# Norm-weight operations on GpSimd moved from the first attention slot to the first part

### What does this kernel compute?

```python
def absmean(W):
    gamma = jnp.mean(jnp.abs(W)) + 1e-6
    Ws = W / gamma
    return jnp.sign(Ws) * jnp.minimum(jnp.round(jnp.abs(Ws)), 1.0)
...
x = x + xattn(_layernorm(x), ctx, W_attn, b_attn, W_proj, b_proj)   # causal softmax attention, context keys in front
...
h = jnp.einsum('btd,hd->bth', _layernorm(x), absmean(W_fc))
h = layernorm(gelu(h), ln_w, ln_b)
x = x + jnp.einsum('bth,dh->btd', h, absmean(W_out))
```

### Which lines change?

The call of `norm_weights()` moves from the first slot to just before the slots. The sum that it starts from moves too: its matmul from the output bias to behind the one for the thresholds (`mean_weights`), its reduction and scaling on VectorE from the output bias into `thresholds`, its squares on GpSimd to before the last `token_deviations`, and the loads of `ln_w` and `ln_b` to before the third load of tokens. The values' matmul that reuses the bank now waits until both the thresholds' scaling and the reduction have read it (`gam_read` 2 where it was 1). The sum has other columns of the same PSUM bank.

```diff
-        LNW = ps[:, 6, D:D + HJ]
+        LNW = ps[:, 6, D + HJ:D + 2 * HJ]
...
+            sp.dma_start(lnw[:, :], ln_w.rearrange("(p j) -> p j", j=HJ)).then_inc(small_ld, 16)
+            sp.dma_start(lnb[:, :], ln_b.rearrange("(p j) -> p j", j=HJ)).then_inc(small_ld, 16)
             load_x(2)
...
             def load_late():
-                sp.dma_start(lnw[:, :], ln_w.rearrange("(p j) -> p j", j=HJ)).then_inc(small_ld, 16)
-                sp.dma_start(lnb[:, :], ln_b.rearrange("(p j) -> p j", j=HJ)).then_inc(small_ld, 16)
...
             context_values(0)
+            pool.wait_ge(small_ld, 32)
+            pool.tensor_tensor(lnx[:, 6, :], lnw[:, :], lnw[:, :], ALU.mult).then_inc(ln_own, 1)
             token_deviations(3)
...
-            pool.wait_ge(small_ld, 32)
-            pool.tensor_tensor(lnx[:, 6, :], lnw[:, :], lnw[:, :], ALU.mult).then_inc(ln_own, 1)
             context_values(1)
...
                 if g == 0:
-                    norm_weights()
                     pool.wait_ge(wt_read, 2 * KD)
...
+            norm_weights()
             for i in range(NG // 2 - 1):
...
             def thresholds():
                 dve.wait_ge(gam_full, 1)
+                dve.tensor_reduce(span[:, 3:4], LNW, AX.X, ALU.add).then_inc(gam_read, 1)
                 dve.tensor_scalar(gam[:, 2:4], GAM, TERN_EPS, 0.5, ALU.add, ALU.mult).then_inc(gam_read, 1)
-                dve.wait_ge(gam_read, 1)
+                dve.wait_ge(gam_read, 2)
                 dve.tensor_scalar(gam[:, 4:6], gam[:, 2:4], -1.0, None, ALU.mult).then_inc(thr_ready, 1)
+                dve.tensor_scalar(span[:, 0:1], span[:, 3:4], 1e-30, PEAK ** -2, ALU.max, ALU.mult).then_inc(ln_norm, 1)
...
             def output_bias():                                    # VectorE
                 dve.wait_ge(bv_full, 1)
-                dve.tensor_reduce(span[:, 3:4], LNW, AX.X, ALU.add).then_inc(ln_full_w, 1)
...
-                    dve.wait_ge(ln_full_w, 1)
-                    dve.tensor_scalar(span[:, 0:1], span[:, 3:4], 1e-30, PEAK ** -2, ALU.max, ALU.mult)\
-                        .then_inc(ln_norm, 1)
...
                     if b == 0 and j == EARLY:
-                        pe.wait_ge(gam_read, 1)
+                        pe.wait_ge(gam_read, 2)
...
                                                                   # output_bias, TensorE
-                pe.wait_ge(small_ld, 32)
-                pe.wait_ge(ln_own, 3)
-                pe.matmul(LNW, ones[:, :], lnx[:, 6, :], start=True, stop=True, skip_group_check=True).then_inc(bv_full, 1)
+                ins.then_inc(bv_full, 1)
...
             def mean_weights():
-                pe.matmul(GAM, mean_w[:, :], gam[:, 0:2], start=True, stop=True).then_inc(gam_full, 1)
+                pe.matmul(GAM, mean_w[:, :], gam[:, 0:2], start=True, stop=True)
+                pe.wait_ge(ln_own, 3)
+                pe.matmul(LNW, ones[:, :], lnx[:, 6, :], start=True, stop=True, skip_group_check=True).then_inc(gam_full, 1)
```

More of the change, by code:

```diff
@@ L329, in build @@
         hi_gel, lo_gel, quarter, sums_own = sem("hi_gel"), sem("lo_gel"), sem("quarter"), sem("sums_own")
-        ln_full_w, ln_norm, ln_own, rs_own = sem("ln_full_w"), sem("ln_norm"), sem("ln_own"), sem("rs_own")
+        ln_norm, ln_own, rs_own = sem("ln_norm"), sem("ln_own"), sem("rs_own")
         fo_full, fo_read, dve_e, ve4, rs4 = sem("fo_full"), sem("fo_read"), sem("dve_e"), sem("ve4"), sem("rs4")
```

### What did one profiled run look like?

How to read it: one execution, slowest core, us unless ns; L and a number is a source line. 1 busy time by engine, 2 the same in 40 slices (tenths; PEclk the granted TensorE clock), 3 DMA queues, 4 the chain that set the end, 5 groups by cost and what they waited for, 6 DMA issues and landing times.

```text
span 428.3 us, 8303 instructions
## 1 busy us (share of the span) xinstructions
PE 366.2 (86%) x2540; PEld 148.1 (35%) x2540; DVE 342.5 (80%) x1172; ACT 303.3 (71%) x440; POOL 175.2 (41%) x285
## 2 busy tenths in 40 slices
PE   1798789978499899998999998898999789889992
PEld 0352534442122222222222222222133246666662
DVE  5746466788488998998989989999945468997996
ACT  2366153366478787977878888788877887689990
POOL 7533899105813614426327227136166610211011
PEclk9999899998889999999999999999999999999998
DMA  7554313400000000000005100004100212010111
GB/s 259 189 162 153 90 50 102 148 2 4 24 2 26 27 3 25 28 0 28 28 1 186 64 8 27 33 25 153 71 28 27 77 57 101 0 51 2 49 51 49
DMA packets 23663, 25.80 MB, mean 60 GB/s; under 512 B 5147, under 2 KB 18818, under 8 KB 23491
## 3 DMA queue, kind: packets, MB, share of 16 engines
q1 hardware_dynamic: 22768, 25.01, 17.5%
q10 hardware_dynamic: 850, 0.27, 0.3%
HBM read 12.05 MB, written 6.42 MB: 43 GB/s over the span
## 4 chain that ended last, share of the span: by engine, by line
PE 59%; DVE 19%; issue 9%; ACT 7%; POOL 4%; DMA 1%; DVEq 0%; SPq 0%; ACTq 0%; POOLq 0%
PE ps L1448 16%; PE ps L1499 13%; DVE junk L1092 11%; PE ps L1362 6%; PE ps L1516 5%; PE ps L1590 5%; PE ps L1377 4%; PE ps L1601 4%; PE ps L1475 3%; DVE mpart L1092 2%; ACT probs L918 2%; DMA ctx_t<-in_ctx 1%; PE ps L1350 1%; POOL w2t L696 1%; ACT wT L936 1%
## 5 line engine op out<-in xcount | busy, mean ns | idle before, releaser
L1092 DVE CUSTOM_DVE_ANT_0 junk<-ps,window 128x512 bf16<-128x512 f32 (+3 forms) x448 | 219.6, 544 | 30.6 <-PE ps L1448 28.1
L918 ACT ACTIVATE probs<-ps,scales 128x1024 f32<-128x1024 f32 (+4 forms) x224 | 186.7, 882 | 45.7 <-PE ps L1516 44.6
L1448 PE MATMUL ps<-stk,stq 64*128 64x512 f16 (+3 forms) x448 | 119.9, 333 | 24.9 <-DVE mpart L1092 18.8
L749 POOL TENSOR_SCALAR_AFFINE_SELECT probs<-probs 128x256 f32<-128x256 f32 (+3 forms) x160 | 58.4, 370 | 134.7 <-ACT probs L918 132.6
L1516 PE MATMUL ps<-stq,stk 64*128 64x512 f16 (+4 forms) x448 | 97.2, 331 | 4.2 <-ACT probs L918 4.0
L1499 PE MATMUL ps<-probs,vst 128*17 128x512 f32 (+5 forms) x896 | 93.0, 488 | 0.0
L1448 PEld LDWEIGHTS ps<-stk,stq 64*128 64x128 f16 x448 | 35.2, 94 | 154.8 <-DVE mpart L1092 142.4
L1092 DVE DVE_READ_ACCUMULATOR2_ANT mpart<- 128x1 f32 x448 | 37.0, 83 | 0.2 <-issue 0.2
L1590 PE MATMUL ps<-vst,fcT 128*128 128x512 f16 x128 | 32.4, 379 | 4.2 <-ACT stk L932 1.7
L1362 PE MATMUL ps<-xkT,wqk 128*128 128x512 f32 x64 | 33.7, 659 | 2.1 <-ACT xkT L792 2.1
L1601 PE MATMUL ps<-w2t,wT 128*128 128x258 f16 x128 | 29.8, 273 | 0.8 <-DVE w L1214 0.8
(11 more groups left out here) (186 smaller groups left out, 398.5 us busy)
## 6 DMA issues: line engine op xcount, KB each, us to landing
y_scr<-ystage SPq DMA_DIRECT2D x16, 256.0 KB, 2.0
stq<-parts SPq DMA_DIRECT2D x24, 128.0 KB, 2.1
stk<-parts SPq DMA_DIRECT2D x24, 128.0 KB, 2.1
out<-stk SPq DMA_DIRECT2D x8, 256.0 KB, 2.2
x_a<-in_x SPq DMA_DIRECT2D x3, 512.0 KB, 3.7
wT<-in_x SPq DMA_DIRECT2D x2, 512.0 KB, 5.6
probs<-in_L_ffn_W_fc SPq DMA_DIRECT2D x1, 1024.0 KB, 8.8
probs<-in_L_ffn_W_proj SPq DMA_DIRECT2D x1, 1024.0 KB, 10.7
```

Source lines behind the costliest of these rows:

```text
L749: pool.affine_select(out=part, in_=part, compare_op=ALU.is_ge, fill=0.0, base=tok + a + MEM - P * j, pattern=[[0, 2], [1, dw]], channel_mu ...
L918: act.activation(probs[(NS * g + s) % PB][0:rows, 2 * k:2 * k + 2, 0:w], SC[k][0:rows, :, 0:w], ACT.Exp, scale=scales[0:rows, 3:4]).then_i ...
L1092: dve.tensor_tensor_reduce(junk[local % MXB][:, 0:w], MX[local % MXB][:, 0:w], window[:, start:start + w], 1.0 / SHIFT, LOWEST, ALU.add, A ...
L1448: pe.matmul(MX[local % MXB][:, 0:w], stq[rows, G, h // 2, qi * P:(qi + 1) * P], stk[rows, G, h // 2, key:key + w], start=True, stop=True). ...
```

### How fast was the old version?

| what | value |
| --- | --- |
| time, median of 3 runs (lowest to highest) | 430.89 us (429.58 to 437.35) |
| the profiled execution: time, span | 430.0 us, 428.3 us |
| busy: TensorE, VectorE, ScalarE, GpSimd | 86%, 80%, 71%, 41% of the span |
| chain that ended last, by engine | TensorE 59%, VectorE 19%, ScalarE 7%, GpSimd 4% |
| VectorE's reduction of the sum of squares (L1048) | 0.17 us, at 86.84 us |
| TensorE's two matmuls for the thresholds, at 40.73 us | 0.38 us together |
| VectorE's two threshold operations (L1041, L1043), at 44.67 us | 0.15 and 0.17 us |

### Did it help?

Change in run time: -1.7%.

The changed kernel takes 422.51 us (median of 4 runs, 422.08 to 424.51); the kernel before, with one more run, has a median of 430.51 us. The ratio is 0.983 with a 95% interval of 0.9811 to 0.9849: faster by 1.7%. One run of the kernel before, 437.35 us, was in a slower state and is left out of the ratio. In the profiled executions the span goes from 428.3 to 420.3 us, 8.0 us.

The account below looks back on a forecast made before the run. The prediction took GpSimd to bound the kernel in the first attention slot, and only there. From 430.89 us it took 4.5 us for that slot and 0.3 us for the first part: 426.1 us, range 423.0 to 428.8.

Parts of the forecast that it names:

- the first part: Before the attention slots: the sum costs a few tenths beside the thresholds, returns as much at the output bias; net 0.3 us gained.
- the wait that it named: First attention slot: TensorE waits 5.49 us, before 116.22 us, on GpSimd's split of the next maxima.
- Main cause: First attention slot: GpSimd's fifteen norm-weight operations delay the split; moving them takes 8.19 us out of that chain.
- the alignment of the first slot with the second: First slot at the next one's pace: 15.68 us from 110.83 us gives 126.51 us, before 131.02 us; 4.5 us gained.
- The ceiling that was none: First attention slot: the 5.49 us wait is the most that TensorE gains at once.
- the later pace: First slot after the removed wait: runs like the next slot, 15.68 us from mask start to the following first split.
- That not all 8.19 us could come back: First slot: w2t and split would end near 107.9 us, before ScalarE finishes the scores masked next at 110.83 us.
- The other side: Before the slots: the early sum waits for late norm-weight loads, delays value matmuls and ternary weights some 5 us; about 432 us.

### Why was the prediction right in its mechanism and short in its size?

The prediction said 426.1 us, with 4.5 us gained in the first slot and 0.3 us in the first part. Measured were 422.51 us, just under the lower end of its range (423.0 us): the wait that it named is the cause, and 8.0 us came back where it forecast 4.8.

**Main cause: right.** GpSimd ran 8.19 us of small dependent operations ahead of the split that TensorE needs next. TensorE had nothing else and waited 5.49 us. With the operations in a stretch where GpSimd idled 16.53 us, the wait is gone. With these operations alone put back into the slot, and everything else of the change kept, the kernel took 429.36 us instead of 422.51 us, and the wait was there again with 5.46 us.

**The step that failed: the alignment of the first slot with the second.** The prediction took the pace of the second slot, 15.68 us from a certain mask of GpSimd (the second behind the split) to the next slot's first split, which is right: the changed kernel takes 123.47 - 107.80 = 15.67 us. But it started the count at 110.83 us, the end of ScalarE's last work ahead of the wait, and so came to 126.51 us and 4.5 us gained. That was not the work which the mask waits for. ScalarE had gone one step further while GpSimd was held up. Of these rows of the kernel before, the first is the operation that belongs to the mask, ending 2.5 us earlier; the second is its like in the second slot:

```profile
107.72 0.60 ACT L918 ACTIVATE probs<-ps,scales 128x410 f32<-128x410 f32 x1 [0.23 <-PE ps L1516]
...
144.55 0.60 ACT L918 ACTIVATE probs<-ps,scales 128x410 f32<-128x410 f32 x1 [0.23 <-PE ps L1516]
```

In the second slot it ends at 145.15 us, 0.13 us before the mask at 145.28 us; the tiles tell the steps apart, with 410 columns here and 1024 in the step behind it. Counted from 107.72 + 0.60 = 108.32 us the same sum gives 124.00 us and a gain of 131.02 - 124.00 = 7.0 us. Measured in the slot: 23.07 + 14.80 us before, 17.32 + 13.58 us after, 6.97 us gained.

**The ceiling that was none.** The prediction called the wait of 5.49 us the most that TensorE could gain at once, and let the later pace lower it. The wait cost more than its length: behind it TensorE ran at a granted clock of 0.50, then 0.68, for 6 us, and the rest of the slot took 14.80 us where the changed kernel takes 13.58 us. With the operations in the slot but TensorE kept busy by 22 useless matmuls during the wait, the clock stayed at 1.00 and that stretch took 13.58 us again. So 1.2 us of the gain are the clock. The Trainium skill, "TensorE: Matmul & The Clock Gate", Part 1, says that the throttled state is the default and that activity releases it; the traces here agree, with 0.50 behind an idle 5.49 us and 1.00 where the matmuls filled it. The pace of the second slot, taken at full clock, holds these 1.2 us already, so the sum with the right start reaches the 7.0 us without naming them.

**A slack, then the full length.** That not all 8.19 us could come back was right. In the changed kernel the split is done 2.65 us before TensorE turns it; where TensorE waits, it turns a split 0.14 us after its end (116.08 and 116.22 us), so some 2.5 us of GpSimd work are free there. With 3.6 us of the operations left in the slot TensorE waited 0.57 us and the kernel took 423.53 us, 1.0 us more by the medians, where a cost in proportion would be 3.1 us. From 3.6 to 8.2 us of operations the time rose by 5.83 us: 4.6 us of length and the 1.2 us of the clock.

**The first part: right in size, not all understood.** Moving the sum from the output bias saved the 0.3 us that were forecast: there VectorE went from 86.71 us to its next maximum at 88.02 us, and now goes from 86.40 to 87.41 us. It also lets the operations end at 84.24 us: with the sum left at the output bias they ended at 95.50 us, held up the first split and gave 423.89 us, 1.4 us more than the whole change by the medians, with runs that overlap. Another 0.34 us came off the fourth slot, which takes 29.94 or 29.95 us in all four kernels with the early sum and 30.29 us in both with the late sum; its cause was not tried and stays open.

**The other side did not happen.** The prediction feared that the sum, put ahead of the thresholds, would wait for late loads of the norm weights and cost some 5 us. Issued right behind the two feed-forward weights of 1024 KB each, the loads took 9.3 us to land instead of 1.8 and 1.6 us. But they are issued from 5.41 us on, and GpSimd squares the weights at 35.36 us and TensorE sums them at 40.67 us, both without a wait.

### What carries over to other kernels?

When a stalled stretch is aligned with an undisturbed one to get the time after a change, match the rows by tile shape and step, not by which row is last before the stall: engines that are not held up run ahead. A wait of TensorE can cost more than its length: behind 5.49 us of waiting came 1.2 us of loss at half clock, behind 0.57 us none, so look at the granted clock behind the wait. It can also cost less: with the call alone moved and the sum left late, TensorE waited 1.59 us at the start of the slot, and the next slot's first split was only 0.78 us later than in the changed kernel. Work on an engine with a low share (GpSimd here, 41%) was free in this slot up to a slack at the next operation that somebody waits for, and cost its length past it; move what exceeds the slack, even small operations in a chain, to where that engine idles.

### What did the runs show of the hardware?

Four powers on GpSimd make more than half of the fifteen operations, 4.48 of 8.19 us in the kernel before: of 8 elements on each of 128 partitions a power takes 1.68 us, a product 0.20 us.

TensorE's granted clock also falls at the start of the first slot, without a wait of TensorE over 0.97 us from 74 us on, and for a time that differs from one execution to the next with the same work. In the changed kernel, and in the kernel with TensorE kept busy, at the same place ahead of the added matmuls:

```profile
92.50:95.00 2.50, 1.64 (x9) 0.66 (x9) 1.91 (x7) 1.80 (x3) 0.70 (x3) 1.00 0.00 0
95.00:97.50 2.50, 1.87 (x15) 0.65 (x15) 2.33 (x13) 1.98 (x5) 1.09 (x3) 0.88 0.01 1
97.50:100.00 2.50, 2.50 (x12) 0.25 (x9) 1.86 (x8) 1.63 (x2) 0.81 (x2) 0.50 0.01 2
100.00:102.50 2.50, 2.10 (x28) 0.98 (x24) 1.57 (x11) 1.92 (x4) 0.70 (x2) 0.94 0.02 7
```

```profile
92.50:95.00 2.50, 2.17 (x9) 0.77 (x9) 1.59 (x6) 1.37 (x3) 0.42 (x2) 0.52 0.00 0
95.00:97.50 2.50, 1.86 (x13) 0.63 (x13) 2.27 (x12) 2.27 (x4) 1.03 (x4) 0.50 0.02 4
97.50:100.00 2.50, 2.50 (x16) 0.50 (x12) 2.31 (x9) 1.95 (x2) 0.76 (x2) 0.50 0.01 2
100.00:102.50 2.50, 2.50 (x24) 0.67 (x20) 0.96 (x10) 1.14 (x2) 0.60 (x2) 0.50 0.00 0
```

By these shares the clock is low for some 3.4 us in the first and nearly 10 us in the second, an estimate. GpSimd comes to its work behind the masks at 104.14 instead of 103.20 us, 0.94 us later, of which 0.18 us stand already at the first split. A difference of this size between two executions, here or in a time, is therefore no evidence on a change by itself.
